# Eleven picked tables instead of ten, programs without loops, and one-hots compared over 513 columns

## The chip, the core and the metric

One core of a Trainium2 chip runs the kernel. Its engines work side by side and meet only at semaphores: TensorE (PE, with its weight loads as PEld), VectorE (DVE), ScalarE (ACT), GpSimd (POOL), and SyncE (SP), which only issues transfers. The metric is the time of one execution on the device in microseconds; lower is better.

## The reference

A recommendation tower over 2048 samples. For each sample 27 embedding rows of 128 numbers are looked up, one in each table; every two of the 27 are multiplied (351 products), 16 dense numbers are appended, and three layers follow.

```python
e = jnp.stack([tbl_0[ids[:, 0]], ..., tbl_26[ids[:, 26]]], axis=1)      # (2048, 27, 128), float32
x = jnp.einsum('bfd,bgd->bfg', e, e)
z = x[:, tril_i, tril_j]                                                # k = -1, 351 of them
h = jnp.concatenate([z, dense_ctx], axis=1)                             # 367
h = jnp.maximum(h @ W_top1 + b_top1, 0.0)                               # 512
h = jnp.maximum(h @ W_top2 + b_top2, 0.0)                               # 256
y = h @ W_top3
```

Ten tables have 1000 rows, eight 1250, eight 12,500 and one 125,000.

## The kernel before

The 2048 samples are worked off in eight blocks of 256, each of two halves of 128 (a sample per partition). An embedding row comes to the chip in one of two ways.

**Gathered** tables: POOL issues an indirect DMA (L363) that fetches 128 rows by the numbers in `idx` into `emb`, one per table and half. TensorE transposes each 128x128 tile (`turn`, L398) into a PSUM bank, and ACT copies it to `emb_t` (L587). POOL may fetch a half of the next block only when its `idx` is loaded, and SP loads that only after the half before is turned (L318).

**Picked** tables: ten tables of 1000 rows are kept on the chip in `parts`, as 125 partitions x 8 chunks, each split into a high and a low part whose sum is the full number. DVE compares the ids of a block with the row number of a chunk (`make`, L719) and so makes a one-hot matrix for two tables at once, 125x512; TensorE multiplies it with both parts of both tables (`pick`, L438, four matmuls a chunk), and ACT copies the sum out (L573). Four one-hot buffers stand between DVE and TensorE. One of the ten tables (`PICKED[0]`) is gathered in even blocks and picked in odd ones, so blocks have 18 or 17 gathered tables: 36 or 34 gathers, 280 in all, and 144 or 160 pick matmuls (1216 in all).

For each sample a matmul of its 27 columns with themselves gives the 27x27 products (`grams`, L420), 16 samples times 4 quadrants to a unit, two units per half. ACT copies the units to `gram`, SP stores it to HBM (L326, L327) and loads it again in another layout as `z` (L231, 12 transfers a block, 117 pairs each). ACT and DVE split `z` into parts, then come layer 1 (L447), layer 2 (L477) and layer 3 (L502) on TensorE with ACT and DVE between.

The order is written out by hand, one program per engine, in `step`. While TensorE works on the transposes and grams of block b, it also picks the first tables of block b+1 and runs the layers of block b-1. `step` stands once for the first block, twice in a Fori loop, and once for the last. In the last, the transposes use four banks and DVE helps to copy them, and layer 2 of the block before is held until the last gram is stored (L525).

At the start SP loads the picked tables one by one through three stage buffers; ACT makes the high part (L655), DVE the low part (L760).

Of the kernel before, what the change touches and what calls it, by code (L numbers as in the profile page):

```python
# [7 lines left out]
F = len(VOCAB)  # L8
# [5 lines left out]

P = 128
BLOCK = 256
BLOCKS = SAMPLES // BLOCK
HALVES = BLOCK // P
CHUNKS = 8
# [4 lines left out]
ROWS = 1000 // CHUNKS  # L24

WIDE = 120
PLACES = GATHERED + PICKED[1:]
NG, NP = len(GATHERED), len(PICKED)
ROWS_T = F + NP
GROUP = 3  # L30
GROUPS = NG // GROUP
TBANKS = HALVES * GROUPS
PBANKS = NP // 2
ONEHOTS = 4
QUADS = 4
# [3 lines left out]
GBANKS = BLOCK // (QUADS * FILL)  # L39
# [6 lines left out]
DFROM = [0, 0, 5]  # L46
N1, N2 = H1 // P, H2 // P


def pair_rows():  # L50

    rows = []
    for c in range(ZCHUNKS):
        for k in range(1, RING + 1):
            for a in range(c * AROWS, (c + 1) * AROWS):
                i, j = PLACES[a], PLACES[(a + k) % F]
                i, j = max(i, j), min(i, j)
                rows.append(i * (i - 1) // 2 + j)
    return rows


def row_of(place, p):

    return NP + place if p else F - 1 - place


def dlrm_tower(nc, ids_g, ids_p, tables, dense_t, w1_pairs, w1_dense, b1, w2, b2, w3, out):
# [6 lines left out]
    with ctx:  # L76
# [6 lines left out]
        def sem(name):  # L83
            return ctx.enter_context(nc.semaphore(name))

        idx = sb("idx", [P, HALVES, NG], i32)
        emb = sb("emb", [P, HALVES, NG, D], f32)
        emb_t = sb("emb_t", [P, BLOCK, ROWS_T], f32)  # L90
        parts = sb("parts", [ROWS, NP, 2, CHUNKS, D], f32r)
        ids_wide = sb("ids_wide", [P, PBANKS, 2 * BLOCK], u16)
        row_int = sb("row_int", [P, CHUNKS], i32)
        row_no = sb("row_no", [P, CHUNKS], f32)
        onehot = sb("onehot", [ROWS, ONEHOTS, 2 * BLOCK], f32r)
        ident = sb("ident", [P, P], f32)
        gram = sb("gram", [P, F, SPAN], f32)
        z = sb("z", [P, ZCHUNKS, BLOCK], f32)
# [6 lines left out]
        hid = sb("hid", [P, 2, BLOCK], f32)  # L105
# [4 lines left out]
        STAGES = 3  # L110
        stage = sb("stage", [P, STAGES, CHUNKS * D], f32)
        w1_stage = stage[:, 1:STAGES].rearrange("p n s -> p (n s)")
        odd_stage = stage[0:ROWS, 0]
        w2_stage = gram[:].rearrange("p f s -> p (f s)")


        gram_dram = nc.dram_tensor("gram_dram", (2, QUADS, 32, WRAPPED, SPAN), f32, kind="Internal").ap()

# [4 lines left out]
        p_mlp = [pb(f"p_mlp{i}") for i in range(2)]  # L123


        table_in = [sem(f"table_in{i}") for i in range(STAGES)]
        odd_in = sem("odd_in")
        w2_in = sem("w2_in")
        weights_in = sem("weights_in")
        idx_in = [sem(f"idx_in{h}") for h in range(HALVES)]  # L130
        wide_in = [sem(f"wide_in{w}") for w in range(PBANKS)]
        gathers_begun = sem("gathers_begun")
        gathered = [[[sem(f"gathered{p}{h}{g}") for g in range(GROUPS)] for h in range(HALVES)]
                    for p in range(2)]
# [6 lines left out]
        rows_known = sem("rows_known")  # L141
        gram_zeroed = sem("gram_zeroed")
        table_high = sem("table_high")
        table_split = sem("table_split")
# [8 lines left out]
        odd_copied = sem("odd_copied")  # L153
# [16 lines left out]
        WEIGHT_LOADS = ZCHUNKS + 2 + 3  # L170
        WEIGHT_PIECES = 2 + ZCHUNKS
        Z_LOADS = [QUADS + (d > 0) for d in DROWS]
        ZK = [ZROWS + d for d in DROWS]

        AHEAD = 3

        LAST = BLOCKS - 1
        turn_banks = p_turn + p_pick
        sum1_banks = p_pick + p_gram


        def before(b, p, u):
            return b - 1, 1 - p, (u + p - 1)

        def after(b, p, u):
            return b + 1, 1 - p, (u + p)

        def embeddings(p, place, n, sample, samples):

# [4 lines left out]
        def is_(b, n):  # L194
            return isinstance(b, int) and b == n

        def blocks(eng, step):

            step(0, 0, 0)
            with eng.Fori(0, BLOCKS // 2 - 1) as i:  # L200
                step(i * 2 + 1, 1, i)
                step(i * 2 + 2, 0, i + 1)
            step(BLOCKS - 1, 1, BLOCKS // 2 - 1)

        early, late = range(0, ONEHOTS), range(ONEHOTS, CHUNKS)

        def tables_of(w, p):

            return range(max(2 * w, 1 - p), 2 * w + 2)

        def columns(w, p):

            n = tables_of(w, p)
            return slice(n[0] % 2 * BLOCK, (n[-1] % 2 + 1) * BLOCK)

        def group(g, p):

            return range(g * GROUP, min((g + 1) * GROUP, NG - p))

        GROUP_PAIRS = [range(g, g + 2) for g in range(0, GROUPS, 2)]  # L220

        def load_pairs(eng, p, c, loaded):

            for q in range(QUADS):

# [7 lines left out]
        def table_stage(n):  # L233


            return stage[0:ROWS, (n - 1) % STAGES]

# [3 lines left out]
        def _(sp):  # L241
            def load_idx(b, h):
                sp.dma_start(idx[:, h], ids_g[bass.ds(b, 1), h].rearrange("o p g -> (o p) g"))\
                    .then_inc(idx_in[h], 16)

            def load_wide(b, p, w):
                n, cols = tables_of(w, p), columns(w, p)
                sp.dma_start(ids_wide[:, w, cols],  # L248
                             ids_p[bass.ds(b, 1), n[0]:n[-1] + 1].rearrange("o n s -> o (n s)")
                             .broadcast_to([P, cols.stop - cols.start])).then_inc(wide_in[w], 16)  # L250
# [617 lines left out]
```

## Time and profile before

| | |
|---|---|
| time, median of 3 runs | 408.97 us (408.37 to 410.98) |
| the profiled execution | 408.28 us |
| its span | 406.5 us |
| granted TensorE clock, mean | 0.923 |
| POOL busy | 288.8 us (71%), 291 instructions |
| PE busy | 324.7 us (80%), 6136 matmuls |
| DVE busy | 183.6 us (45%), 405 instructions |
| ACT busy | 147.9 us (36%), 284 instructions |
| moved by DMA | 44.32 MB, mean 109 GB/s |

Spans are counted from the first instruction. A group of instructions is one source line on one engine; its row gives the count, the busy time, the mean of one, and the idle time of the engine just before them with what ended it. "issue" is idle time in which the engine waited for nothing that the profile shows. The granted clock is a share of full speed, 1.0 being 2.4 GHz and 0.5 being 1.2 GHz. Matmuls overlap, so their busy times are longer than the distance from start to start.

### The profile page before, as it was taken

The page shows a single profiled execution, that of the slowest core. Times are in us where ns is not written, and L with a number is a line of the kernel's source. Part 1 is how long each engine was busy: PE and PEld are TensorE (multiplying, and loading weights), DVE is VectorE, ACT ScalarE, POOL GpSimd, SP SyncE. Part 2 cuts the span into 40 slices and gives each one's busy share as a digit, 9 for nine tenths or more (in the row PEclk, how much of TensorE's full clock was granted, in tenths as well). Part 3 has the DMA queues.
Part 4 walks back from the last instruction along what each step waited for, and adds up shares of the span by engine and source line. Part 5 has one row for each costly group of instructions (what it writes and reads, how often), then busy time and mean ns, then how long its engine had stood idle before and what let it go on. Part 6 is the DMA issues. An engine that isn't in the chain of part 4 may idle for free.

```text
span 406.5 us, 14654 instructions
## 1 busy us (share of the span) xinstructions
PE 324.7 (80%) x6136; PEld 308.1 (76%) x6136; DVE 183.6 (45%) x405; ACT 147.9 (36%) x284; POOL 288.8 (71%) x291
## 2 busy tenths in 40 slices
PE   0786787589987899597997899689996899877386
PEld 0786686579986799597996798678996798766276
DVE  3797583146534263163715462356533372423011
ACT  2425442125432263134533362224531362325114
POOL 5778877777777777777777777777777777776020
PEclk9999999698998899698999999698998999898579
DMA  6989414531264312733236312742254321622310
GB/s 150 246 202 248 114 49 135 158 94 53 50 199 112 82 49 54 225 87 76 48 125 178 92 48 55 229 101 58 52 180 128 82 53 50 203 73 53 131 39 1
DMA packets 35348, 44.32 MB, mean 109 GB/s; under 512 B 21332, under 2 KB 27092, under 8 KB 35289
## 3 DMA queue, kind: packets, MB, share of 16 engines
q1 hardware_dynamic: 26200, 24.92, 21.8%
q0 software_dynamic: 9088, 18.49, 18.0%
q8 instruction: 52, 0.85, 0.9%
q14 instruction: 8, 0.06, 0.0%
HBM read 32.88 MB, written 10.49 MB: 107 GB/s over the span
## 4 chain that ended last, share of the span: by engine, by line
POOL 45%; PE 23%; issue 19%; DMA 6%; SPq 5%; ACT 1%; DVE 0%; POOLq 0%; ACTq 0%
POOL emb L363 45%; PE p_pick L438 10%; PE p_gram L420 4%; SPq L231 4%; PE p_mlp L447 3%; PE p_turn L398 3%; DMA emb<-in_tbl,idx 2%; DMA idx<-in_ids_g 2%; PE p_mlp L477 2%; DMA gram_dram<-gram 1%; SPq L248 1%; PE p_turn L477 1%; DMA z<-gram_dram 1%; PE p_mlp L502 0%; PE p_pick L447 0%
## 5 line engine op out<-in xcount | busy, mean ns | idle before, releaser
L363 POOL DMA_INDIRECT emb<-in_tbl,idx x280 | 285.6, 1020 | 86.8 <-issue 84.1
L719 DVE TENSOR_SCALAR onehot<-ids_wide,row_no 125x512 fp32r<-125x512 uint16 (+1 forms) x320 | 144.6, 493 | 117.3 <-PE p_pick L438 108.6
L438 PE MATMUL p_pick<-onehot,parts 125*128 125x256 f32 x1216 | 170.5, 301 | 14.1 <-DVE parts L760 10.9
L438 PEld LDWEIGHTS p_pick<-onehot,parts 125*128 125x128 f32 x1216 | 161.7, 208 | 14.8 <-issue 10.8
L398 PE MATMUL p_turn<-ident,emb 128*128 128x128 f32 x274 | 46.2, 303 | 33.2 <-DMA emb<-in_tbl,idx 19.2
L420 PE MATMUL p_gram<-emb_t 128*27 128x27 f32 x4096 | 54.0, 195 | 21.7 <-issue 17.1
L420 PEld LDWEIGHTS p_gram<-emb_t 128*27 128x27 f32 x4096 | 45.0, 106 | 31.4 <-issue 27.3
L587 ACT ACTIVATE emb_t<-p_turn 128x384 f32<-128x384 f32 x92 | 47.3, 561 | 48.6 <-PE p_turn L398 41.3
L398 PEld LDWEIGHTS p_turn<-ident,emb 128*128 128x128 f32 x274 | 34.3, 155 | 37.4 <-issue 27.5
L573 ACT ACTIVATE emb_t<-p_pick 128x512 f32<-128x512 f32 (+1 forms) x40 | 29.8, 746 | 81.3 <-PE p_pick L438 81.3
L602 ACT ACTIVATE gram<-p_gram 128x432 f32<-128x432 f32 x32 | 17.0, 531 | 68.1 <-PE p_gram L420 63.0
L447 PE MATMUL p_mlp<-z_parts,w_parts 117*128 117x256 f32 (+2 forms) x252 | 33.0, 292 | 2.2 <-DVE z_parts L735 2.2
L447 PEld LDWEIGHTS p_mlp<-z_parts,w_parts 117*128 117x128 f32 (+2 forms) x252 | 32.2, 200 | 2.5 <-DVE z_parts L735 2.5
L477 PE MATMUL p_mlp<-hid_parts,w_parts 128*128 128x256 f32 x168 | 24.0, 303 | 5.5 <-DMA gram_dram<-gram 5.5
L477 PEld LDWEIGHTS p_mlp<-hid_parts,w_parts 128*128 128x128 f32 x168 | 22.5, 206 | 5.8 <-DMA gram_dram<-gram 5.6
L741 DVE TENSOR_TENSOR hid_parts<-hid,hid_parts 128x256 fp32r<-128x256 f32 x32 | 13.6, 426 | 26.4 <-ACT hid_parts L628 26.4
L746 DVE COPY y_sb<-p_mlp 128x2 f32 (+1 forms) x8 | 1.3, 159 | 45.4 <-PE p_mlp L502 45.4
L735 DVE TENSOR_TENSOR z_parts<-z,z_parts 117x256 fp32r<-117x256 f32 (+2 forms) x24 | 8.8, 417 | 18.8 <-ACT z_parts L616 18.8
L655 ACT ACTIVATE parts<-stage 125x1024 fp32r<-125x1024 f32 x9 | 9.5, 1060 | 20.8 <-DMA stage<-in_tbl 20.8
L625 ACT ACTIVATE hid<-p_mlp,b_sb 128x256 f32<-128x256 f32 x28 | 13.3, 474 | 8.6 <-PE p_mlp L447 8.5
L634 ACT ACTIVATE hid<-p_mlp,b_sb 128x256 f32<-128x256 f32 x14 | 6.6, 475 | 20.4 <-PE p_mlp L477 20.4
L628 ACT ACTIVATE hid_parts<-hid 128x256 fp32r<-128x256 f32 x32 | 13.4, 418 | 1.0
(37 smaller groups left out, 72.6 us busy)
## 6 DMA issues: line engine op xcount, KB each, us to landing
gram_dram<-gram SPq DMA_DIRECT2D x8, 864.0 KB, 3.9
stage<-in_tbl SPq DMA_DIRECT2D x10, 480.0 KB
ids_wide<-in_ids_p SPq DMA_DIRECT2D x36, 128.0 KB
emb<-in_tbl,idx POOLq DMA_INDIRECT x280, 2.8
gram_dram<-gram SPq DMA_DIRECT2D x8, 416.0 KB
z<-gram_dram SPq DMA_DIRECT2D x92, 29.2 KB
stage<-in_w_pairs SPq DMA_DIRECT2D x3, 234.0 KB
gram<-in_w SPq DMA_DIRECT2D x1, 512.0 KB
```

The costliest lines, as they stand in the source:

```text
L231: eng.dma_start(z[0:ZROWS, c, q * SPAN:(q + 1) * SPAN], pairs).then_inc(loaded, 16)
L363: pool.indirect_dma_start(emb[:, h, g], None, tables[GATHERED[g]], bass.IndirectOffsetOnAxis(idx[:, h, g:g + 1], 0),).then_inc(gathered[p] ...
L398: last = pe.transpose(bank[:, k * P:(k + 1) * P], emb[:, h, place], ident[:])
L420: last = pe.matmul(p_gram[v % 2][32 * q:32 * q + F, k * F:(k + 1) * F], e, e, start=True, stop=True)
L438: last = pe.matmul(p_pick[(p + w) % 2][:, cols], parts[:, n, part, c], onehot[:, c % ONEHOTS, cols], start=c == 0 and part == 0 and n == t ...
L447: last = pe.matmul(bank[:, 0:BLOCK], w1_parts[0:ZK[c], wp, c, n * P:(n + 1) * P], z_parts[0:ZK[c], zp, c], start=c == 0 and wp == zp == 0, ...
L477: last = pe.matmul(bank[:, 0:BLOCK], w2_parts[:, wp, n, m * P:(m + 1) * P], hid1_parts[:, hp, n], start=n == 0 and wp == hp == 0, stop=n = ...
L573: act.activation(embeddings(p, NG - 1 + n[0], len(n), 0, BLOCK), p_pick[(p + w) % 2][:, columns(w, p)].rearrange("p (n s) -> p s n", s=BLOCK),
L587: act.activation(embeddings(p, g * GROUP, n, h * P, P), bank[:, 0:n * P].rearrange("p (k s) -> p s k", k=n), ACT.Copy).then_inc(turned_cop ...
L602: act.activation(columns, p_gram[v % 2][:, 0:FILL * F].rearrange("p (k f) -> p f k", f=F), ACT.Copy)\
L719: dve.tensor_scalar(onehot[:, c % ONEHOTS, cols], ids_wide[0:ROWS, w, cols], row_no[0:ROWS, c:c + 1], None, ALU.is_equal).then_inc(onehot_ ...
L741: dve.tensor_tensor(hid1_parts[:, 1, n], hid[:, n % 2], hid1_parts[:, 0, n].bitcast(f32), ALU.subtract).then_inc(hid1_split, 1)
```

## The change

Eleven tables are picked in every block: the ten of 1000 rows, and one of 1250 (10 chunks of 125 rows, `large_parts`, alone in its PSUM bank, so its one-hots are 256 wide). The other 16 are gathered in every block: 32 gathers a block, 256 in all, in groups of four tables. A block has 50 one-hots and 180 pick matmuls (400 and 1440 in all). All of `idx` is loaded at the start; before the gathers of a group POOL waits until the same group of the block before is turned. All programs are unrolled in Python, with constant waits. `step(b)` picks the whole of block b+1 (the first step those of blocks 0 and 1, the last none). The grams are four units with picks between them; layer 1 comes in two halves between transposes; layers 1 to 3 of block 6 all come ahead of the last grams. In the last block the pairs are loaded by SP, ACT and POOL, a third each, and DVE copies no transposes. The stage buffers share their memory with `z`, `hid` and `gram`.

The one-hots are compared over 513 columns (261 for the large table), of which 512 (256) are used. In the source they are written as 3 runs for the ids and 19 runs for the result (3 and 9 for 261).

The core of the diff, shortened:

```diff
-PICKED = [f for f in range(F) if VOCAB[f] == 1000][:10]
-GATHERED = [f for f in range(F) if f not in PICKED] + PICKED[:1]
-GROUP = 3
+PICKED = [f for f in range(F) if VOCAB[f] == 1000] + [VOCAB.index(1250)]
+GATHERED = [f for f in range(F) if f not in PICKED]
+GROUP = 4
+SPARE = 6
+COMPARED = {2 * BLOCK: (513, 3, 19), BLOCK: (261, 3, 9)}
...
-            def step(b, p, u):
-                for h in range(HALVES):
-                    pool.wait_ge(idx_in[h], (b + 1) * 16)
-                    pool.sem_inc(gathers_begun, 1)
-                    for g in range(NG - p):
-                        pool.indirect_dma_start(
-                            emb[:, h, g], None, tables[GATHERED[g]],
-                            bass.IndirectOffsetOnAxis(idx[:, h, g:g + 1], 0),
-                        ).then_inc(gathered[p][h][g // GROUP], 16)
+            for b in range(BLOCKS):
+                if b < 2:
+                    pool.wait_ge(idx_in[b], 16)
+                for h in range(HALVES):
+                    for g in range(GROUPS):
+                        if b > 0:
+                            pool.wait_ge(turned, turns_done(b - 1, h, g))
+                        for n in range(g * GROUP, (g + 1) * GROUP):
+                            pool.indirect_dma_start(
+                                emb[:, h, n], None, tables[GATHERED[n]],
+                                bass.IndirectOffsetOnAxis(idx[:, b, h, n:n + 1], 0),
+                            ).then_inc(gathered[h][g], 16)
...
-                    dve.tensor_scalar(onehot[:, c % ONEHOTS, cols], ids_wide[0:ROWS, w, cols],
-                                      row_no[0:ROWS, c:c + 1], None, ALU.is_equal).then_inc(onehot_made, 1)
+                    number = c if CHUNKS[w] == SMALL else SMALL + c
+                    n, runs_in, runs_out = COMPARED[width(w)]
+                    dve.tensor_scalar(onehot[:, made % ONEHOTS, 0:n].rearrange("p (r s) -> p r s", r=runs_out),
+                                      ids_wide[0:ROWS, w, 0:n].rearrange("p (r s) -> p r s", r=runs_in),
+                                      row_no[0:ROWS, number:number + 1], None, ALU.is_equal)\
+                        .then_inc(onehot_made, 1)
...
+            def step(b):                        # vector; the order of its one-hots and splits
+                for w in range(3):
+                    make(b + 1, w, all_of[w])
+                make(b + 1, 3, early)
+                low_of_z(b - 1)
+                make(b + 1, 3, late)
+                make(b + 1, 4, early)
+                low_of_hid1(b - 1)
+                make(b + 1, 4, late)
+                make(b + 1, 5, range(LARGE - 1))
+                copy_y(b - 1)
+                make(b + 1, 5, range(LARGE - 1, LARGE))
...
+            def last_layers():                  # scalar
+                act.wait_ge(z_split, LAST * ZCHUNKS)
+                act.wait_ge(gram_stored, BLOCKS * 16)
+                act.wait_ge(wrap_stored, BLOCKS * 16)
+                load_pairs(act, LAST % 2, 1, z_in[1])
```

TensorE around the grams, before: in the first step the grams of the first half stand in one piece of 128 between picks of blocks 0 and 1.

```order
L438 MATMUL p_pick<-onehot,parts 128x256 x32
L420 MATMUL p_gram<-emb_t 27x27 x128
L398 MATMUL p_turn<-ident,emb 128x128 x6
L438 MATMUL p_pick<-onehot,parts 128x256 x32
L398 MATMUL p_turn<-ident,emb 128x128 x6
L438 MATMUL p_pick<-onehot,parts 128x256 x32
L398 MATMUL p_turn<-ident,emb 128x128 x6
L438 MATMUL p_pick<-onehot,parts 128x256 x32
```

TensorE in a middle step of the change, from the last group of the first half to layer 1 of the block before:

```order
L395 MATMUL p_turn<-ident,emb 128x128 x4
L411 MATMUL p_pick<-onehot,parts 128x256 x16
L426 MATMUL p_gram<-emb_t 27x27 x64
L411 MATMUL p_pick<-onehot,parts 128x256 x16
L426 MATMUL p_gram<-emb_t 27x27 x64
L411 MATMUL p_pick<-onehot,parts 128x256 x32
L395 MATMUL p_turn<-ident,emb 128x128 x4
L411 MATMUL p_pick<-onehot,parts 128x256 x16
L395 MATMUL p_turn<-ident,emb 128x128 x4
L432 MATMUL p_mlp<-z_parts,w_parts 128x256 x18
```

The grams have moved apart, with picks of the next block behind each, and the transposes come in fours.

VectorE in a middle step of the change, the whole step (the sizes are those of the built instructions' results):

```order
L751 TENSOR_SCALAR onehot<-ids_wide,row_no 125x513 x28
L769 TENSOR_TENSOR z_parts<-work,z_parts 117x256
L769 TENSOR_TENSOR z_parts<-work,z_parts 122x256
L769 TENSOR_TENSOR z_parts<-work,z_parts 128x256
L751 TENSOR_SCALAR onehot<-ids_wide,row_no 125x513 x8
L775 TENSOR_TENSOR hid_parts<-work,hid_parts 128x256 x4
L751 TENSOR_SCALAR onehot<-ids_wide,row_no 125x513 x4
L751 TENSOR_SCALAR onehot<-ids_wide,row_no 125x261 x9
L780 COPY y_sb<-p_mlp 128x2
L751 TENSOR_SCALAR onehot<-ids_wide,row_no 125x261
```

A one-hot's result is built as one run of 513 columns on 125 partitions; the 19 runs of the source do not show in it. Before, the same instruction was 125x512.

## Rows read from the trace of the kernel before

**Rows 1.** The page's chain of waits, shares of the span by engine.

```profile
POOL 45%; PE 23%; issue 19%; DMA 6%; SPq 5%; ACT 1%; DVE 0%; POOLq 0%; ACTq 0%
```

**Rows 2.** The costliest group: xcount, busy us, mean ns, idle before and its releasers.

```profile
L363 POOL DMA_INDIRECT emb<-in_tbl,idx x280 | 285.6, 1020 | 86.8 <-issue 84.1 <-DMA idx<-in_ids_g 2.7
```

**Rows 3.** The line of the gathers by itself: ns min/median/max, first and last start.

```profile
L363 POOL DMA_INDIRECT emb<-in_tbl,idx x280: 940/945/3458, 3.4 to 373.1; - x140
```

**Rows 4.** Line groups in the stretches 0:50, 97:144 (twice) and 362:374.5.

```profile
L363 POOL DMA_INDIRECT emb<-in_tbl,idx x32 | 38.0, 1188 | 11.3 <-issue 9.4 <-DMA idx<-in_ids_g 1.8
...
L363 POOL DMA_INDIRECT emb<-in_tbl,idx x37 | 37.0, 1001 | 11.3 <-issue 11.0 <-DMA idx<-in_ids_g 0.3
L719 DVE TENSOR_SCALAR onehot<-ids_wide,row_no 125x512 fp32r<-125x512 uint16 x40 | 19.0, 508 | 16.2 <-PE p_pick L438 16.2
...
L363 POOL DMA_INDIRECT emb<-in_tbl,idx x10 | 9.6, 956 | 3.0 <-issue 3.0
```

**Rows 5.** Timeline: start us, us, engine, line, what, count, idle before; from 200 on.

```profile
200.10 3.52 DVE L719 TENSOR_SCALAR onehot<-ids_wide,row_no 125x512 fp32r<-125x512 uint16 x8
...
201.40 1.18 POOL L363 DMA_INDIRECT emb<-in_tbl,idx  x1 [0.30 <-DMA idx<-in_ids_g]
```

**Rows 6.** VectorE's timeline at the start, and one line group by form.

```profile
20.70 2.35 DVE L760 TENSOR_TENSOR parts<-stage,parts 125x1024 fp32r<-125x1024 f32 x2
...
28.70 1.67 DVE L719 TENSOR_SCALAR onehot<-ids_wide,row_no 125x512 fp32r<-125x512 uint16 x4
...
L735 DVE TENSOR_TENSOR z_parts<-z,z_parts 117x256 fp32r<-117x256 f32 x8 | 3.3, 418 | 16.6 <-ACT z_parts L616 16.6
```

**Rows 7.** TensorE's timeline in a stretch without waits, 328 to 342.

```profile
328.44 4.49 PE L447 MATMUL p_mlp<-z_parts,w_parts 117*128 117x256 f32 x36
332.76 0.82 PE L398 MATMUL p_turn<-ident,emb 128*128 128x128 f32 x6
333.34 3.88 PE L438 MATMUL p_pick<-onehot,parts 125*128 125x256 f32 x32
337.14 1.82 PE L420 MATMUL p_gram<-emb_t 128*27 128x27 f32 x128
338.90 3.14 PE L477 MATMUL p_mlp<-hid_parts,w_parts 128*128 128x256 f32 x24
```

**Rows 8.** The chain's last gather (start, us), then the timeline of the end.

```profile
373.09 2.55 DMA emb<-in_tbl,idx
...
376.70 2.62 PE L420 MATMUL p_gram<-emb_t 128*27 128x27 f32 x239 [0.58 <-issue]
...
386.75 5.15 PE L477 MATMUL p_mlp<-hid_parts,w_parts 128*128 128x256 f32 x24 [5.50 <-DMA gram_dram<-gram]
...
394.85 0.72 ACT L616 ACTIVATE z_parts<-z 122x256 fp32r<-122x256 f32 x2 [2.13 <-DMA z<-gram_dram]
```

**Rows 9.** The page's transfers: count, KB each, median us from issue to landing.

```profile
gram_dram<-gram SPq DMA_DIRECT2D x8, 864.0 KB, 3.9
```

**Rows 10.** SP's timeline, the first and the last transfer of one block's z.

```profile
214.52 6.57 SPq L231 DMA_DIRECT2D z<-gram_dram  x8
...
225.13 0.37 SPq L295 DMA_DIRECT2D z<-in_dense_t  x1
```

**Rows 11.** ACT's timeline, the first and the last of the nine loaded tables.

```profile
8.29 1.06 ACT L655 ACTIVATE parts<-stage 125x1024 fp32r<-125x1024 f32 x1 [6.26 <-DMA stage<-in_tbl]
...
33.13 1.06 ACT L655 ACTIVATE parts<-stage 125x1024 fp32r<-125x1024 f32 x1 [1.18 <-DMA stage<-in_tbl]
```

**Rows 12.** TensorE by stretch: us, busy (x), granted clock, DMA share, GB/s.

```profile
386.50:392.00 5.50, 5.15 (x24) 0.56 0.24 52
392.00:399.00 7.00, 5.72 (x44) 1.00 0.06 14
```

**Rows 13.** Line groups of TensorE over the whole span: picks and layer 3.

```profile
L438 PE MATMUL p_pick<-onehot,parts 125*128 125x256 f32 x1216 | 170.5, 301 | 14.1 <-DVE parts L760 10.9 <-DVE onehot L719 3.3
...
L502 PE MATMUL p_mlp<-w_sb,hid 128*128 128x1 f32 x64 | 8.5, 249 | 1.7 <-ACT hid L634 1.2 <-issue 0.5
```

More of the change, by code:

```diff
@@ L192, in embeddings, with slot, piece_parts, weight_slot @@
                            [[ROWS_T * BLOCK, P], [ROWS_T, samples], [step, n]])
[L194 to L220, printed above, removed]
+        def slot(i):
+            n, _, chunks = PIECES[i]
+            return work[0:ROWS, i % STAGES * SMALL * D:(i % STAGES * SMALL + chunks) * D]
+        def piece_parts(i, part):
+            n, first, chunks = PIECES[i]
+            if n < NS:
+                return parts[:, n, part].rearrange("p c d -> p (c d)")
+            return large_parts[:, part, first:first + chunks].rearrange("p c d -> p (c d)")
+        def weight_slot(i):
+            return work[0:weight_rows(i), i % 2 * 512:(i % 2 + 1) * 512]
+        def weight_rows(i):
+            return ZK[i] if i < ZCHUNKS else P
+        def weight_parts(i, part):
+            if i < ZCHUNKS:
+                return w1_parts[0:ZK[i], part, i]
+            k = (i - ZCHUNKS) * 2
+            return w2_parts[:, part, k:k + 2].rearrange("p k n -> p (k n)")
+        def weight_loads(i):
+            return sum(1 + (j < ZCHUNKS and DROWS[j] > 0) for j in range(i % 2, i + 1, 2))
         def load_pairs(eng, p, c, loaded):
@@ L424, in pick, with turn @@
-            def pick(b, p, u, w, chunks=range(CHUNKS)):
-                if is_(b, 0):
-                    pe.wait_ge(table_split, tables_of(w, p)[-1])
-                if chunks[0] == 0 and not (is_(b, 0) and w < 2):
-                    pe.wait_ge(picked_copied, b * PBANKS + (w - 1))
+            def turn(b, h, g):
+                pe.wait_ge(gathered[h][g], (b + 1) * (16 * GROUP))
+                r = turns_done(b, h, g)
+                if r > 2:
+                    pe.wait_ge(turned_copied, r - 2)
+                for k in range(GROUP):
+                    last = pe.transpose(p_turn[g % 2][:, k * P:(k + 1) * P], emb[:, h, g * GROUP + k], ident[:])
+                last.then_inc(turned, 1)
@@ new lines, in step @@
+            def step(b):
+                turn(b, 0, 0)
+                pick(b + 1, 0, early)
+                turn(b, 0, 1)
+                pick(b + 1, 0, late)
+                turn(b, 0, 2)
+                pick(b + 1, 1, early)
+                turn(b, 0, 3)
+                pick(b + 1, 1, late)
+                grams(b, 0)
+                pick(b + 1, 2, early)
+                grams(b, 1)
+                pick(b + 1, 2, late)
+                pick(b + 1, 3, early)
+                turn(b, 1, 0)
+                pick(b + 1, 3, late)
+                turn(b, 1, 1)
+                layer1(b - 1, range(0, 2))
+                turn(b, 1, 2)
+                layer1(b - 1, range(2, N1))
+                pick(b + 1, 4, early)
+                turn(b, 1, 3)
+                pick(b + 1, 4, late)
+                layer2(b - 1)
+                grams(b, 2)
+                pick(b + 1, 5, ahead)
+                layer3(b - 1)
+                grams(b, 3)
+                pick(b + 1, 5, rest)
@@ L826, in _ @@
-            blocks(dve, step)
-            low_of_z(LAST)
-            copy_y(LAST - 1)
-            low_of_hid1(BLOCKS - 1)
-            copy_y(BLOCKS - 1)
+            dve.wait_ge(spare_zeroed, PBANKS)
+            first_step()
+            for b in range(1, LAST):
+                step(b)
+            last_step()
 def kernel(**inputs):
```

840 lines of the change are left out of this document (422 added, 418 removed).

## The prediction, on record before the changed kernel ran

> **What bounds it now.** I read the chain of waits first, for who ends last: the gathers of POOL take 45% of it, TensorE 23%, and the 19% called issue is mostly the pause between gathers [rows 1]. The group of costliest instructions says the same from the other side: 280 gathers, 285.6 us busy, and 84.1 us of idle time before them that waited for nothing; only 2.7 us waited for the row numbers [rows 2]. So POOL runs without a break from 3.4 us to 373.1 us [rows 3], one gather every (373.1 - 3.4) / 279 = 1.325 us. Everything else fits beside it and follows. After the last gather comes a serial end: it lands at 373.09 + 2.55 = 375.64 [rows 8], and the span ends at 406.5, so 30.9 us.
>
> **What a gather costs.** Fastest 0.940, median 0.945 us, longest 3.458 [rows 3]; with the pause of 0.305 (84.1 / 276) that is 1.247. The 280 would take 349.2; from 3.41 to the end of the last one it is about 371, so 21.8 us are slowing. The line groups by stretch show where it comes from [rows 4]: between 362 and 374.5, with no one-hot made, a gather has 0.956; between 97 and 144, with 40 one-hots, 1.001, so 37 x 0.059 = 2.2 us or 0.055 per one-hot; in the first 50 us 1.188, with one-hots and the splitting of the tables beside it. The timeline shows one gather of 1.18 beside a run of eight one-hots [rows 5]. Over the steady stretches it comes to about 0.051 per one-hot (320 x 0.051 = 16.3), which leaves 5.5 us for the eleven large subtractions, 0.5 each.
>
> **The change, part by part.**
>
> *Gathers: 280 to 256.* 24 x 1.247 = -29.9 us on POOL, whose pace sets the end. Seven small memsets and an iota more on POOL lie before the first gather, while the row numbers are still on their way; nothing is added.
>
> *One-hots: 320 to 400, and one more large subtraction plus smaller ones.* At 0.051 the 80 more slow the gathers by 4.1 us, and the subtractions by about 1.5. This holds if an odd comparison works like an even one. The trace has no odd one, so I bound it. As now: four one-hots of 512 take 1.67 us [rows 6], about 0.417 each, 0.49 to 0.51 where POOL is beside them [rows 4]. If an odd one went as the subtractions go: 0.418 for 256 columns, and two of 1024 in 2.35 [rows 6], about 1.17 each, so 1.0 ns a column or a little over; 257 columns more than 256 bring 0.42 to 0.68 or 0.69. I take 0.42 alone and 0.49 beside gathers, since the built program, as its order shows, has a single run of 513 columns and not the runs that the source writes; one column more is the nearest case to the row.
> The Trainium skill, "Vector Engine (DVE) Microarchitecture Reference", section 5.1, says that a one-source operation in SBUF takes two columns a cycle when the outermost counts of source and result are even, or odd and equal; by it the merged 513 against 513 stays in that mode, while 3 runs against 19 would leave it.
>
> *Picks: 1216 to 1440 matmuls.* The steady stretch of TensorE gives starts to starts [rows 7]: 32 picks 3.80 (0.12 each), six transposes 0.58 (0.10), 128 gram matmuls 1.76 (0.0137), 36 of layer 1 4.32, 24 of layer 2 3.14; layer 3 is 8.5 / 8 = 1.1 a block [rows 13]. A step of the changed kernel has 180 picks (21.6), 32 transposes (3.4), 256 grams (3.5) and the layers (8.5): 37.0 us, where before it was 152 picks and 34. Its one new stall: the z of the block before. SP begins its loads about 4 us after the gram is stored (3.9 to landing [rows 9]) and needs 225.13 + 0.37 - 214.52 = 11 us for them [rows 10], so z has landed and is split some 19 us into the step; VectorE stands at that split before the second half of table pair 3, which TensorE reaches after about 17. That is 2.7 us: 39.7 a step. POOL needs 32 x 1.247 + 50 x 0.051 = 42.5 for the same step, so this stays beside POOL, with 2.8 us of cover a step.
>
> *First step.* It now makes the picks of two blocks. The ninth table begins its split at 33.13, the first at 8.29 [rows 11], 3.1 us apiece, so the twelfth piece is ready near 44.5; behind it TensorE has 200 picks, grams and half the transposes, 29.2 us, and ends at 74. VectorE's 100 one-hots (39.4) and subtractions (16.7) from 6 us on end before. POOL comes to block 2, whose rows may only be overwritten after block 1 is turned, at 3.4 + 64 x 1.355 = 90. So the new waits of POOL on `turned` cost nothing while TensorE is within 16 us; if it lost them, every microsecond would show. Inside the step POOL wants the second half turned at 68, TensorE gets there at 52 to 64.
>
> *Fori to unrolled.* Register work vanishes from the queues of TensorE and VectorE; the pause of 0.305 between gathers is the same in the first, already unrolled, step, so nothing.
>
> *Grams in four units, layers split.* They remove TensorE's waits for a gram bank (1 to 2 us per half). TensorE isn't the bound: nothing.
>
> *The end.* The last pairs are now loaded from three queues instead of two: the second third need not wait for its turn on SP, which let its split begin only at 394.85 [rows 8]; -1.1 at the layer. But layer 2 of block 6, which filled the time before the last z, is moved forward: its 24 matmuls took 5.15 us there [rows 8], at a granted clock of 0.56, mostly the lower level of 1.2 GHz, and the layer after it had 1.00 [rows 12]. TensorE will now come to the last layer 1 idle and on the lower level; at 5.15 / 24 = 0.215 instead of 0.12 for some 24 of its matmuls that is +2.3. Four transposes and a copy of 512 columns instead of two and 256: +0.4. Bounds -1.5 and +3.5; I take +1.1, so 32.0.
>
> **Sum.** POOL: 256 x 1.247 = 319.2; slowing 400 x 0.051 + 7 = 27.4; together 346.6. Last gather starts at 3.4 + 346.6 - 1.25 = 348.8 and lands at 351.3; + 32.0 = 383.3 of span. The profiled execution took 408.28 against its span of 406.5, so +1.8: **385 us**. Its own time is 0.7 below the median of 408.97, so this is set against 409. Own range: slowing 0.04 to 0.065 per one-hot, -4 to +6, and the end's bounds: 378 to 392.
>
> **Rivals.**
> 1. *Odd runs take effect* (one column a cycle, gathers undisturbed, VectorE and TensorE set the end). For: the source asks for it, and no row excludes that odd counts are slow. Against: the built program's single run. The first step then has 80 x 0.68 + 20 x 0.41 + 16.7 = 79 us on VectorE and ends near 88; a step is 37.0 plus 2.2 (28 one-hots before the z split come at 0.68 while TensorE wants them at 0.60), 1.4 (hidden-layer split between pairs 4) and 0.6: 41.2. Six of them 247; the last step 17.6 up to its last grams (transposes 3.4, first grams 1.8, layers 8.5, hand-overs 3.9); from there to the end 406.5 - 376.7 [rows 8] and the 1.1 from above, 30.9; with the 1.8 that makes 385.5, **385 us** by another road. 0.17.
> The skill's rule of the same section, read for runs of 3 and 19, gives this case.
> 2. *Odd runs take effect and TensorE keeps up*: POOL alone, 319.2 + 7: lands at 331, with 32.0 and 1.8 **365 us**. It needs steps of TensorE under 39. 0.06.
> 3. *Slower*: as 1, but with a hand-over between VectorE and TensorE in each of the 50 one-hots of a step, for only four are buffered. The time is 138.3 (88 + 17.6 + 30.9 + 1.8) + 6 steps, so it reaches 409 at 45.1 a step, that is from 0.08 us more per one-hot; at 0.15 (a step of 48.7) it is **430**. For: TensorE and VectorE would both work without slack. Against: TensorE waited for one-hots only 3.3 us in all [rows 13]. 0.05.
> 4. *POOL waits for the new `turned`*, with steps of TensorE of 45 and even one-hots: 74 + 270 + 17.6 + 30.9 + 1.8 = **394**; for: 2.8 us a step is a thin cover; against: 16 us are already in hand. 0.05.
> My forecast has 0.67.
>
> **Range and chances.** From 374 to 396 it takes in the forecast's own range with its lower edge, rival 1 with a step 1.8 us longer or shorter, and rival 4; outside lie rivals 2 and 3. This kernel's measurement can tell about 1% from no change. Faster by over 1% (below 404.9) are the forecast and rivals 1, 2 and 4 nearly whole: 0.90; within 1% 0.05, slower 0.05.
>
> **What would show it.** One-hots of about 0.49 us mean, gathers of 1.05 mean and no wait of POOL longer than its pause: the forecast. One-hots of 0.69 or more with gathers of 0.945: rivals 1 to 3, told apart by POOL's waits for `turned` (none in 2) and the step length in TensorE's rows. Last gather starting near 349. A granted clock near 0.5 as the last layer 1 begins. It is wrong if POOL idles on TensorE anywhere after 90 us.

## The result, and the profile after

The changed kernel took 413.39 us (median of 7 runs, 410.49 to 415.02), the kernel before beside it 409.23 (7 runs). The ratio is 1.008, 95% interval 1.005 to 1.011: slower by a little under 1%, where 385 was forecast. The profiled execution, the fastest of the seven (410.49 us), has a span of 408.7 us. All rows of this section are of the changed kernel. First the page: its chain of waits, three groups, and the queue that carries instructions (packets, MB, share).

```profile
PE 73%; DVE 10%; ACT 5%; DMA 4%; SPq 3%; issue 3%; ACTq 1%; DVEq 0%
...
L377 POOL DMA_INDIRECT emb<-in_tbl,idx x256 | 266.4, 1041 | 80.0 <-issue 76.2
L426 PE MATMUL p_gram<-emb_t 128*27 128x27 f32 x4096 | 58.4, 194 | 15.7 <-issue 9.0
L426 PEld LDWEIGHTS p_gram<-emb_t 128*27 128x27 f32 x4096 | 47.7, 105 | 26.4 <-issue 18.9
L237 POOL DMA_DIRECT2D work<-gram_dram x4 | 2.4, 622 | 42.2 <-DMA gram_dram<-work 42.2
...
q8 instruction: 50, 0.82, 0.8%
```

POOL is gone from the chain, in which it had 45% [rows 1], and TensorE has 73%. Yet the gathers are as forecast: 1.041 us mean. The line of the gathers by itself, and the one-hots by form:

```profile
L377 POOL DMA_INDIRECT emb<-in_tbl,idx x256: 941/947/1962, 2.7 to 347.1; - x128
...
L751 DVE TENSOR_SCALAR onehot<-ids_wide,row_no 125x513 fp32r<-125x513 uint16 x320 | 146.1, 508 | 53.7 <-PE p_pick L411 49.3 <-DMA ids_wide<-in_ids_p 3.5 <-issue 0.4
```

The last gather starts at 347.1, 1.7 before the forecast. POOL then waits 42.2 us for the last grams to be stored. So the sum on POOL was right, and was no longer the sum that counts. TensorE's timeline through one steady step:

```profile
175.35 0.60 PE L395 MATMUL p_turn<-ident,emb 128*128 128x128 f32 x4
...
182.82 2.16 PE L411 MATMUL p_pick<-onehot,parts 125*128 125x256 f32 x16
184.91 2.94 PE L426 MATMUL p_gram<-emb_t 128*27 128x27 f32 x128
187.78 2.17 PE L411 MATMUL p_pick<-onehot,parts 125*128 125x256 f32 x16
189.87 2.44 PE L426 MATMUL p_gram<-emb_t 128*27 128x27 f32 x128
192.24 4.09 PE L411 MATMUL p_pick<-onehot,parts 125*128 125x256 f32 x32
...
197.15 2.17 PE L411 MATMUL p_pick<-onehot,parts 125*128 125x256 f32 x16 [0.38 <-DVE onehot L751]
...
211.63 1.86 PE L426 MATMUL p_gram<-emb_t 128*27 128x27 f32 x128
...
215.59 1.78 PE L426 MATMUL p_gram<-emb_t 128*27 128x27 f32 x128
...
218.61 0.60 PE L395 MATMUL p_turn<-ident,emb 128*128 128x128 f32 x4
```

There is almost no wait in it (0.38 us), and one unit of grams is 128 records, four times a step. From the start of a unit to the start of what follows it, the four take 2.87, 2.37, 1.79 and 1.72 us. Steps 1 and 7 begin with these rows; the first step ends at 88.88, six steps take (347.18 - 88.88) / 6 = 43.05 us each:

```profile
88.88 0.60 PE L395 MATMUL p_turn<-ident,emb 128*128 128x128 f32 x4
...
347.18 1.06 PE L395 MATMUL p_turn<-ident,emb 128*128 128x128 f32 x8 [0.63 <-issue]
...
350.71 1.11 PE L426 MATMUL p_gram<-emb_t 128*27 128x27 f32 x109 [0.80 <-ACT emb_t L594]
353.27 1.50 PE L426 MATMUL p_gram<-emb_t 128*27 128x27 f32 x128 [1.45 <-issue]
357.09 0.35 PE L426 MATMUL p_gram<-emb_t 128*27 128x27 f32 x19 [2.33 <-issue]
364.43 6.11 PE L432 MATMUL p_mlp<-z_parts,w_parts 117*128 117x256 f32 x36 [6.98 <-DVE z_parts L769]
...
378.64 1.49 PE L426 MATMUL p_gram<-emb_t 128*27 128x27 f32 x149 [0.94 <-ACT emb_t L594]
382.49 1.51 PE L426 MATMUL p_gram<-emb_t 128*27 128x27 f32 x107 [2.36 <-issue]
394.87 1.65 PE L432 MATMUL p_pick<-z_parts,w_parts 117*128 117x256 f32 x6 [10.87 <-DVE z_parts L769]
```

The rows from 347.18 on are the last step. Two things in it were not forecast: gram runs with holes of 1.5 to 2.4 us that wait for nothing shown, and 7.0 us of waiting for z of block 6. From 378.64 to the end it is 30.1 us (forecast 30.9).

### The profile page after: what moved, and what is told of

Its sections match the earlier page's. It is cut to its first block, busy times and chain, and to the rows that moved or that the text cites. A ratio compares the mean times of both kernels' runs of the same rounds, so it can differ in the third digit from the quotient of the medians.

```text
span 408.7 us, 14175 instructions
## 1 busy us (share of the span) xinstructions
PE 339.5 (83%) x6336; PEld 322.2 (79%) x6336; DVE 212.5 (52%) x485; ACT 157.4 (39%) x266; POOL 269.8 (66%) x274
## 4 chain that ended last, share of the span: by engine, by line
PE 73%; DVE 10%; ACT 5%; DMA 4%; SPq 3%; issue 3%; ACTq 1%; DVEq 0%
PE p_pick L411 39%; PE p_gram L426 13%; PE p_mlp L432 8%; PE p_mlp L453 5%; PE p_turn L395 5%; DVE onehot L751 4%; SPq L237 3%; DVE parts L758 3%; ACT emb_t L588 2%; DMA gram_dram<-work 2%; DVE z_parts L769 2%; PE p_mlp L469 2%; DMA work<-in_tbl 2%; ACTq L237 1%; DVE w_parts L763 1%
## 5 line engine op out<-in xcount | busy, mean ns | idle before, releaser
L377 POOL DMA_INDIRECT emb<-in_tbl,idx x256 | 266.4, 1041 | 80.0 <-issue 76.2
L751 DVE TENSOR_SCALAR onehot<-ids_wide,row_no 125x513 fp32r<-125x513 uint16 (+1 forms) x400 | 172.2, 481 | 99.6 <-PE p_pick L411 93.4
L588 ACT ACTIVATE emb_t<-p_pick 128x512 f32<-128x512 f32 (+1 forms) x48 | 41.3, 861 | 71.1 <-PE p_pick L411 71.1
L426 PEld LDWEIGHTS p_gram<-emb_t 128*27 128x27 f32 x4096 | 47.7, 105 | 26.4 <-issue 18.9
L594 ACT ACTIVATE emb_t<-p_turn 128x512 f32<-128x512 f32 x64 | 46.2, 732 | 31.5 <-PE p_turn L395 31.5
L606 ACT ACTIVATE work<-p_gram 128x432 f32<-128x432 f32 x32 | 17.0, 532 | 81.1 <-PE p_gram L426 81.1
L775 DVE TENSOR_TENSOR hid_parts<-work,hid_parts 128x256 fp32r<-128x256 f32 x32 | 13.7, 429 | 37.5 <-ACT hid_parts L630 37.5
L237 POOL DMA_DIRECT2D work<-gram_dram x4 | 2.4, 622 | 42.2 <-DMA gram_dram<-work 42.2
L411 PE MATMUL p_pick<-onehot,large_parts 125*128 125x256 f32 x160 | 23.6, 294 | 1.9 <-DVE large_parts L758 1.9
L411 PEld LDWEIGHTS p_pick<-onehot,large_parts 125*128 125x128 f32 x160 | 20.2, 188 | 3.2 <-DVE large_parts L758 2.1
L579 ACT ACTIVATE parts<-work 125x1024 fp32r<-125x1024 f32 x10 | 10.6, 1058 | 23.0 <-DMA work<-in_tbl 23.0
L627 ACT ACTIVATE work<-p_mlp,b_sb 128x256 f32<-128x256 f32 x28 | 13.3, 475 | 6.0 <-PE p_mlp L432 5.4
## 6 DMA issues: line engine op xcount, KB each, us to landing
work<-gram_dram SPq DMA_DIRECT2D x88, 29.2 KB
```

The costliest lines, as they stand in the source:

```text
L237: eng.dma_start(z[0:ZROWS, c, q * SPAN:(q + 1) * SPAN], pairs).then_inc(loaded, 16)
L377: pool.indirect_dma_start(emb[:, h, n], None, tables[GATHERED[n]], bass.IndirectOffsetOnAxis(idx[:, b, h, n:n + 1], 0),).then_inc(gathered ...
L411: last = pe.matmul(p_pick[w % 2][:, cols], rows, onehot[:, hot, cols], start=c == 0 and part == 0 and n == tables_of(w)[0], stop=c == CHUN ...
L426: last = pe.matmul(p_gram[v % 2][32 * q:32 * q + F, k * F:(k + 1) * F], e, e, start=True, stop=True)
L588: act.activation(embeddings(b % 2, NG + n[0], len(n), 0, BLOCK), p_pick[w % 2][:, 0:width(w)].rearrange("p (n s) -> p s n", s=BLOCK), ACT. ...
L594: act.activation(embeddings(b % 2, g * GROUP, GROUP, h * P, P), p_turn[g % 2][:].rearrange("p (k s) -> p s k", k=GROUP), ACT.Copy).then_in ...
```

## The experiments

My theory after reading this: TensorE sets the end. Rivals: the odd comparisons cost (by slowing gathers or VectorE), or POOL's gathers still matter. Ratios are to the kernel before on the same chip, with 95% intervals. The diffs are shortened to their core.

**The comparison even again**

```diff
-COMPARED = {2 * BLOCK: (513, 3, 19), BLOCK: (261, 3, 9)}
+COMPARED = {2 * BLOCK: (512, 1, 1), BLOCK: (256, 1, 1)}
```

> The change with its one-hots compared over the plain 512 (256) columns. Theory A, TensorE sets the end of the change and the merged run of 513 works like one of 512: one-hots stay at 0.50 to 0.51 us, gathers at 1.04, time 409 to 415. Rival B, the odd comparison is what made the change slow: one-hots or gathers change by over 5% and the time falls below 405.

413.86 us, ratio 1.012 (1.003 to 1.021), a span of 408.7 like the change's. Its one-hots of 512 columns:

```profile
L751 DVE TENSOR_SCALAR onehot<-ids_wide,row_no 125x512 fp32r<-125x512 uint16 x320 | 146.2, 508 | 53.9 <-PE p_pick L411 49.3 <-DMA ids_wide<-in_ids_p 3.7 <-issue 0.5
```

A mean of 508 ns, as for 513 columns: as built, the odd comparison costs nothing and brings nothing.

**Three of four gathers**

```diff
-                        for n in range(g * GROUP, (g + 1) * GROUP):
+                        for n in range(g * GROUP, (g + 1) * GROUP - 1):
```

> The change with three gathers of four in each group (192 instead of 256); the fourth table's transpose reads the third's rows, so one table in four is left out, and TensorE, DVE and ACT keep all their work. Theory A (TensorE sets the end): 408 to 414, as POOL is not on the path. Rival C (POOL and its new waits for the transposes set the pace): the gathers' share falls by 64 x 1.35 = 86 us and the time to 340 to 370.

412.65 us, ratio 1.005 (0.999 to 1.010), as theory A expected. 64 gathers less, some 80 us of POOL, move nothing; POOL now waits 89.4 us for transposes. POOL is off the path.

**Half the grams, in the change and in the kernel before**

```diff
-                for k in range(FILL):
+                for k in range(0, FILL, 2):
```

> The change with every second of the 16 sample rows left out of each gram unit (half of the gram matmuls). A unit of 1.75 us becomes 0.88. Theory A (TensorE sets the end, and I had counted its grams at half of their time): a step falls from 43.0 to about 39.5 and then POOL with 42.5 a step takes over, so 14 to 27 us less, 385 to 399. Rival C (POOL sets it): 409 to 413, only the last two units are gained.

> The kernel before with half of the gram matmuls left out, as in the same experiment on the change. If POOL sets the end of the kernel before, only its last two units are gained: 403 to 408. If TensorE did, the halves take 3.5 us from each of eight blocks and it falls to 378 to 390.

The change fell to 381.94 (ratio 0.934, 0.925 to 0.943), the kernel before only to 404.72 (0.989, 0.982 to 0.997), where TensorE then waits 52.5 us for gathers. The same work is worth 31 us in the one and under 5 in the other: the bound has moved. The change fell 3 us below the range I had given (385 to 399). Two of its steps begin at these rows, and TensorE's waits now have gathers among them:

```profile
85.66 0.60 PE L395 MATMUL p_turn<-ident,emb 128*128 128x128 f32 x4
...
276.20 0.60 PE L395 MATMUL p_turn<-ident,emb 128*128 128x128 f32 x4
...
PE p_turn L395 <- DMA emb<-in_tbl,idx: 9.5, 3, 4.2
```

31 is more than the 28 of the matmuls left out (32 half units of 0.88). The step fell from 43.05 to (276.20 - 85.66) / 5 = 38.1, by 4.9, of which 3.5 is the work. The other 1.4 fits the excess that units of 2.4 to 2.9 us had over 1.75, since the only hole of a gram run is 0.2 us here. At the end TensorE waits for gathers, so POOL bounds it too.

**Runs that the builder can't merge**: the ids stand in three runs of 171 at a pitch of 172.

```diff
-                                      ids_wide[0:ROWS, w, 0:n].rearrange("p (r s) -> p r s", r=runs_in),
+                                      ids_wide[0:ROWS, w, :, 0:n // 3],
```

> The change with the ids really laid out in three runs (171 columns at a pitch of 172; 87 for the large table), so that the source of the comparison cannot be merged and has 3 runs against one of 513. Two transfers instead of one bring the ids of a pair. If such an operation takes one column at a time: one-hots of 0.69 us instead of 0.51, gathers of 0.95 instead of 1.04; theory A (TensorE sets the end, one-hots now come slower than it uses them) gives 1 to 4 us more a step, 416 to 436. Rival B' (undisturbed gathers help): 385 to 405. If the runs change nothing: one-hots 0.51 and 410 to 415.

443.31 us, ratio 1.083 (1.073 to 1.093), above the 436 that I had as the upper end. Its groups of POOL and VectorE:

```profile
L383 POOL DMA_INDIRECT emb<-in_tbl,idx x256 | 249.2, 974 | 126.2 <-issue 73.5 <-PE p_turn L401 51.6 <-DMA idx<-in_ids_g 1.1
L757 DVE TENSOR_SCALAR onehot<-ids_wide,row_no 125x513 fp32r<-125x513 uint16 (+1 forms) x400 | 247.5, 687 | 75.0 <-PE p_pick L417 65.6 <-DMA ids_wide<-in_ids_p 6.5 <-issue 1.7
```

Over the one-hots of both sizes the mean is 0.687 where the change has 0.481, the median 0.737, and gathers go from 1.041 to 0.974. So what the source asks for is real and helps the gathers, but the price falls on the engines that set the end: steps of 45.5, a first step of 107.7. By form, the one-hots of 513 and 261 columns have means of 0.508 and 0.374 us in the change and 0.739 and 0.478 here, so 252 columns more cost 0.53 ns each in the one and 1.04 in the other. The Trainium skill, "Vector Engine (DVE) Microarchitecture Reference", section 5.1, gives two columns a cycle where the outermost counts are even, or odd and the same on both sides. The trace agrees on both sides: 513 against 513 kept the time of 512, and 3 runs against one of 513 took twice as long for each further column.

**The grams in two pairs again**: two units of a half without picks between.

```diff
                 grams(b, 0)
-                pick(b + 1, 2, early)
                 grams(b, 1)
+                pick(b + 1, 2, early)
```

> The change with the two gram units of a half next to each other again, as before the change, ahead of the picks. Theory A with a hole of 1.5 to 1.7 us between the halves as in the kernel before: in the change the first unit of a half took 2.3 to 2.9 us instead of 1.75 anyway, so 0 to 1.5 us more a step: 412 to 424. If the spreading of the grams is what costs: under 408.

434.97 us (4 runs, 428.19 to 435.45), above the 424 that I had as the upper end; the lowest too is 15 over the change. The profiled execution took 435.21, 7 more than the lowest, so its rows show where the time can go, and not how much of it each time. TensorE's row for the grams, and two pieces of its timeline:

```profile
L426 PE MATMUL p_gram<-emb_t 128*27 128x27 f32 x4096 | 59.9, 195 | 25.9 <-issue 18.7 <-ACT emb_t L594 1.7 <-ACT emb_t L588 0.8
...
223.92 3.85 PE L426 MATMUL p_gram<-emb_t 128*27 128x27 f32 x256
227.70 0.50 PE L411 MATMUL p_pick<-onehot,large_parts 125*128 125x256 f32 x2
230.07 2.08 PE L411 MATMUL p_pick<-onehot,large_parts 125*128 125x256 f32 x8 [1.87 <-issue]
231.95 1.70 PE L469 MATMUL p_mlp<-w_sb,work 128*128 128x1 f32 x8
```

The idle time called issue doubled, and it comes inside a run of grams or behind it, on whatever stands there. In this execution more is lost behind a hole than in it: behind the one of 1.87 us the granted clock is 0.50 from 230.0 to 235.8, the level of 1.2 GHz, where it was 1.00 in the gram run before, and layer 3 takes 1.70 us instead of 0.95. So the part of the change that moves grams apart is worth 15 to 20 us, and I had priced it at nothing.

**The last step in another order**: all of block 7's transposes and grams first, the layers of block 6 behind them, its z landing meanwhile.

```diff
+                for g in range(GROUPS):
+                    turn(LAST, 1, g)
+                grams(LAST, 2)
+                grams(LAST, 3)
                 layer1(LAST - 1, range(N1))
                 layer2(LAST - 1)
                 layer3(LAST - 1)
```

> The change with its last step reordered: the transposes and grams of block 7 all come first, the layers of block 6 after them (TensorE and ACT), and the last pairs are loaded by SP and POOL alone. Theory A: in the change TensorE stood 7.0 us before the layer of block 6, since no picks are left to cover the loading of z, and the last grams wait behind those layers; now they start at about 358 instead of 378.6, z of block 7 is loaded behind that of block 6, and the last layers begin near 378 instead of 394.9: 393 to 398. Rival D (the end is set by the loads of z alone, which come one after the other on SP): 405 to 412.

402.09 us, ratio 0.979 (0.967 to 0.991): faster than both, though less than expected (393 to 398). Its last step, whose first transpose is at 351.41, 4.2 later than in the change's profile (see the first step below):

```profile
354.94 1.10 PE L428 MATMUL p_gram<-emb_t 128*27 128x27 f32 x109 [0.80 <-ACT emb_t L594]
358.04 1.49 PE L428 MATMUL p_gram<-emb_t 128*27 128x27 f32 x128 [2.00 <-issue]
362.14 0.48 PE L428 MATMUL p_gram<-emb_t 128*27 128x27 f32 x19 [2.62 <-issue]
...
369.06 1.32 PE L428 MATMUL p_gram<-emb_t 128*27 128x27 f32 x128 [0.84 <-issue]
372.99 0.63 PE L428 MATMUL p_gram<-emb_t 128*27 128x27 f32 x38 [2.61 <-issue]
```

The wait for z ahead of layer 1 is 2.1 us instead of 7.0; what is left is holes, 128 records apart. From the first transpose to the end it is 48.9 us (the change: 61.5).

**The same, a third of block 6's pairs loaded by POOL**

```diff
+            pool.wait_ge(gram_stored, LAST * 16)
+            pool.wait_ge(wrap_stored, LAST * 16)
+            load_pairs(pool, (LAST - 1) % 2, 2, z_in_last)
```

> The reordered last step, and POOL, whose gathers are done by then, loads a third of the z of block 6 beside SP. Theory A: z of block 6 is there 3 to 4 us earlier, and so are SP's loads for block 7: 389 to 395, 2 to 4 us under the reordering alone.

404.17 us, ratio 0.979 (0.966 to 0.991). No gain, where 2 to 4 us were expected. The loads of z were no longer what the last step waited for: ScalarE rounds z of block 6 behind its copy of the last grams, at 374.10 without and at 377.39 with POOL's help, and the same 2.1 us follow in both.

**Half units**: eight pieces of 64 records a step, with other work between any two; without and with the new last step.

```diff
-                grams(b, 0)
+                grams(b, 0, 0)
                 pick(b + 1, 2, early)
-                grams(b, 1)
+                grams(b, 0, 1)
                 pick(b + 1, 2, late)
+                grams(b, 1, 0)
                 pick(b + 1, 3, early)
+                grams(b, 1, 1)
```

> The change with each gram unit of steps 1 to 6 cut in two halves of 64 records, eight pieces with picks, layers or a transpose between any two; nothing is left out and the last step is as in the change. Theory (TensorE sets the end and part of its 43 us a step are holes called issue inside a run of gram matmuls, which come once about 110 records have run without a longer instruction between): the first unit of a half, now 2.2 to 2.9 us for 1.75 us of work, falls to that, a step is 1 to 2 us shorter, six steps give 6 to 12: 399 to 407. Rival (the holes come with the switch to the gram matmuls, one for each start of a run): twice as many starts, the step is as long or longer, 412 to 420.

> The change with the eight half units in steps 1 to 6 and the last step in the order of e5_last_step, its grams of the first half of the block in four pieces with a group of transposes between any two; nothing is left out. Theory (holes of gram runs in steps and last step both cost, and add to what the order of the last step costs): e5's 402 less 6 to 12 for the steps and 1 to 3 in the last step: 387 to 395. Rival (holes come with each start of a run): 402 to 410, no gain beyond e5.

432.86 (ratio 1.053, 1.046 to 1.060) and 413.92 (1.013, 1.007 to 1.018): both miss their theory, by a third cause that it did not have. Of e9_half_units, TensorE, then ScalarE, then VectorE:

```profile
204.21 0.74 PE L426 MATMUL p_gram<-emb_t 128*27 128x27 f32 x64
...
208.35 3.53 PE L411 MATMUL p_pick<-onehot,parts 125*128 125x256 f32 x16 [2.80 <-DVE onehot L756]
...
205.24 0.53 ACT L611 ACTIVATE work<-p_gram 128x432 f32<-128x432 f32 x1 [4.78 <-PE p_gram L426]
205.66 0.86 ACT L593 ACTIVATE emb_t<-p_pick 128x512 f32<-128x512 f32 x1
206.35 1.01 ACT L623 ACTIVATE z_parts<-work 117x256 fp32r<-117x256 f32 x3
...
206.78 1.12 DVE L774 TENSOR_TENSOR z_parts<-work,z_parts 117x256 fp32r<-117x256 f32 x3 [5.05 <-ACT z_parts L623]
```

The halves take 0.74 to 1.14 us, so the holes had mostly gone. But the second unit now ended behind pair 3's first picks, ScalarE copied it before rounding z, VectorE stood at z for 5.05 us with the one-hots of pair 3 behind that, and TensorE waited 2.8 us. Its next 16 picks took 3.53 instead of 2.16, at a granted clock of 0.59 from 208.35 to 210.2 and 0.50 up to 212.0, where it was 1.00 before the wait.

**Half units with that mended**: the fourth piece ahead of pair 3, so that the picks of pair 2 are cut in three, and ScalarE's copy of the second unit behind z. The diff shows ScalarE's part.

```diff
                 copy_gram(b, 0)
-                copy_gram(b, 1)
                 copy_picked(b + 1, 2)
                 high_of_z(b - 1)
+                copy_gram(b, 1)
```

> The change with the eight half units of e9_half_units, but the fourth piece ahead of the picks of pair 3 (behind 3, 6 and 8 chunks of pair 2), and ScalarE rounds z before it copies the second unit; nothing is left out, the last step is as in the change. In e9 the halves took 0.74 to 1.14 us (units without holes) but the second unit ended 5 us later, ScalarE copied it ahead of pair 2 and of z, VectorE waited 5.05 us for z, and pair 3 waited 2.8 us for a one-hot and then ran at 3.5 instead of 2.2 us. Theory (that wait was all that e9 lost, and the holes are worth 1 to 2 us a step): 45.7 a step in e9 less 2.8 and 1.3 is 41.5, six steps 9 us under the change: 400 to 408. Rival (half units cost in themselves, by a clock or supply effect): 413 or more, with steps of 43 to 45 and no wait for one-hots.

> e10_both with the same mend of the steps; nothing is left out. In e10 the last step took 46.3 us from its first transpose to the end where e5_last_step took 48.9 and the change 61.5. Theory: e10's 413.9 less the wait of 4 us in each of six steps, 386 to 396, under both kernels. Rival (half units cost in themselves): 402 to 412.

With the old last step 411.38 (ratio 1.003, 1.000 to 1.007), with the new one **392.81 (0.959, 0.951 to 0.967)**, the best kernel here, 4% under the kernel before and 5% under the change. In both, steps are 41.87 us (43.05 in the change), near the 41.5 expected. The first missed its expected 400 to 408: the last gram unit of block 6 now ends later, so the old last step, which waits for its z, gives 3.0 us back, and in its profile the first step ends at 93.6 instead of 88.9 (see the end of this text), which takes the rest of the 7.1. TensorE at the start and the end of the last step of e12_both_early:

```profile
345.02 1.06 PE L397 MATMUL p_turn<-ident,emb 128*128 128x128 f32 x8
...
361.42 0.63 PE L428 MATMUL p_gram<-emb_t 128*27 128x27 f32 x51 [2.51 <-issue]
364.12 7.02 PE L435 MATMUL p_mlp<-z_parts,w_parts 117*128 117x256 f32 x36 [2.07 <-DVE z_parts L770]
```

From 345.02 to its end at 389.4 it is 44.4 us, where the change has 61.5. So between the two spans lie 7.1 us in six steps and 17.1 in the last, less 4.9 in the first.

## Why the prediction was wrong

Right: the gathers and their slowing (first to last start within 2 us of the forecast), the one-hots at 0.51 beside gathers (for 0.49), the merged 513 columns, the end (30.1 for 30.9), and the low clock in it: TensorE comes to the last layer 1 at a granted clock of 0.59 between 394.8 and 399.5, partly the level of 1.2 GHz, after standing from 386.0 on at 0.50.

Wrong: the comparison of POOL with TensorE, "so this stays beside POOL, with 2.8 us of cover a step". By the prediction's own terms the road over TensorE was 74 + 6 x 39.7 + 17.6 + 30.9 = 360.7 of span, behind POOL's 383.3. It measured 88.9 + 258.3 + 31.5 + 30.1, together 408.7. The 48 us are 26.3, 11.4 and 12.1, less 0.9 in the steady steps and 0.8 in the end:

- **The gram term, 26 us.** "256 grams (3.5)" took the row [rows 7] "x128", 1.76 us, for two units, since the order lists two units as x128. But the order lists a gram matmul once where the trace has two records: 4096 records are 32 units of 128, and a step has four, 7.0 us. That is 3.5 us missing in each of six steps and in the first, and 1.75 in the last, whose end came from rows and had the right size. The halved grams fit only the larger size: a step lost 4.9 us, and half of 3.5 would be 1.75.
- **The steady step came out right by luck.** With 7.0 for the grams the sum is 40.5 + 2.7 = 43.2, measured 43.05. But the 2.7 of waiting for z did not come: in the step shown VectorE splits z from 20.3 us on, and TensorE, at the second half of pair 3 only 21.4 us into the step, waits 0.4 for the next one-hot. In its place the four gram units took 8.75 us instead of 7.0, and the picks 22.7 instead of 21.6.
- **The first step, 11 us.** The large table's picks started at 47.93, not 44.5: tables come every 3.5 us, not 3.1. Behind it 41 us passed instead of 29.2 + 3.5; TensorE's rows show waits of 0.55 to 1.57 us in and around gram runs and for one-hots, which VectorE makes between the splits of weights (5.3 in all; the sum left them out), and 32 picks from 60.68 on that took 5.57 us instead of 4.08, at a granted clock of 0.68.
- **The last step, 12 us.** I had worked out that z of a block is split some 19 us into the step (layer 1 starts 17.25 in: 364.43 - 347.18) and charged 2.7 for it in steady steps, where picks fill the time. In the last step, which has no picks, I charged nothing; it waits 7.0. Its first grams took 6.7 us instead of 3.5, for their holes of 3.8, and layer 1 took 5.9 instead of 4.3, at a granted clock of 0.70. The rest is hand-overs.

No single term would have turned the comparison. With the grams alone put right, TensorE also comes 1.75 us later to the wait for z, and the road is 360.7 + 26.3 - 10.5 = 376.5, still behind POOL's 383.3. It took the first or the last step besides. With half of the grams left out, e3_half_grams came near POOL's road: a span of 377.8.

Rival 4 (POOL waits for `turned`, steps of 45, 394) named the engine and the step length nearly; it was given 0.05 because of "16 us in hand", the reserve that the first step used up. The sign "It is wrong if POOL idles on TensorE anywhere after 90 us" did come, but small: 2.8 us in five waits, the longest 0.96, before the gather at 305.62. POOL ran just ahead of a TensorE of nearly the same length, and the loss lay behind the last gather. The 430 of rival 3 (real odd runs, slower) lies near the 443 of e6_real_runs, but by luck: its first step was to end at 88 with steps of 48.7, and measured are 107.7 and 45.5.

"Grams in four units: TensorE isn't the bound: nothing" failed with the comparison: put together, they cost 15 us or more. "Fori to unrolled" was priced at nothing as well. TensorE of the kernel before stands 4.8 and 3.4 us at the two turns of its loop (up to 167.95 and 257.45, called issue), and the change has no such stop; no run tests it by itself.

Why the change is no faster: it shortened POOL's stretch of gathers by 25 us (to 2.7 to 347.1 from [rows 3]) and gave TensorE the picks of one more table, with a serial last step that waits for z. TensorE's busy time is 83% of the span against 80%.

## What to carry to other kernels

When a change takes work from the engine that bounds, sum the next engine over the whole program, first and last step too, with each count and each duration from the same view; a count of the order with a duration of the trace halved a term here. A latency that a steady step hides has to be charged again where the filler ends. And in programs in strict order, moving a piece on one engine moves what is queued behind its consumer on two others: the half units first lost 20 us so and, with one piece on TensorE and one copy on ScalarE moved, were part of the best kernel.

## What the runs showed of the hardware

**TensorE can run out of instructions.** In the last steps above, gram runs stop for 0.8 to 2.6 us with nothing waited for, at a distance of 128 matmuls and as many weight loads, 256 instructions (x109, x128, x19 above; x90, x128, x38 in e5_last_step). The instruction queue moved 50 packets, 0.82 MB, so 16.4 KB each; TensorE's 2 x 6336 instructions by 256 are 49.5. With half the grams, 4096 instructions less, it moved 16 packets less, which is 256 each again:

```profile
q8 instruction: 34, 0.56, 0.6%
```

The trace also has the times of the packets. In the last step of the change they travel from 351.03 to 351.96, from 354.47 to 355.65 and from 379.72 to 381.17, and TensorE goes on at 353.27, 357.09 and 382.49: 1.31, 1.44 and 1.32 us after each has landed. The first of them in the view of the transfers from 350.9 to 352 us, and a stop of the kernel before, whose packet travels from 378.44 to 379.39:

```profile
q8 instruction: 1, 0.02, 5.3%
...
380.81 0.43 PE L420 MATMUL p_gram<-emb_t 128*27 128x27 f32 x17 [1.49 <-issue]
```

In every profile of this case, each stop of 1 us or more that TensorE's rows call issue (some 50) ends 1.2 to 1.7 us behind such a landing. So these stops are waits for instructions. Short ones of 0.2 to 0.4 us inside the steps are not explained by this.

In dense grams 256 records took 6.7 us (350.71 to 357.44) where two units without holes take 3.5. A packet's worth of them is worked off in 1.5 us (the rows x128), and from one stop's end to the next it is 3.8 (353.27 to 357.09). The Trainium skill, "Runtime: NRT & Kernel Launch", section "Instruction fetch mechanics", has instructions come in blocks of 256 and calls the cost of crossing into the next mostly hidden. Behind picks the trace agrees; behind short fp32 matmuls it does not, and the measurement decides: 18.9 us of idle time called issue before the grams' weight loads in the change, 30.9 with units together, 10.4 with half units (e11_half_units_early).

**The first step differs between executions.** It ended at 88.9 in the change's profile and at 93.8 in e12_both_early's, with TensorE's order the same up to there. Between 15 and 50 us the granted clock was 1.00 in the one and 0.85 in the other. In the profile of the even comparison it was 1.00 as well, and the step ended at 89.3. Profiles are best compared step by step, not by span.
